# Turning the sums of 15 groups with a transposing DMA on 16-bit planes

## What was changed

The transposes of groups 0 to 14 leave TensorE. ScalarE copies `yT` into two planes of 16-bit integers (the low and the high halves of each 32-bit word), issues one transposing DMA from `planes` to `turned_planes` on its own queue, and copies the turned planes back into 32-bit words `z`. VectorE reads `z` in SBUF where it read `turned` in PSUM. The constants that place the steps move; the last group is still turned by TensorE.

```diff
-TURN_AFTER = 4
-STATS_AFTER = 7
-ROOT_AFTER = 9
-NORM_AFTER = 10
-STORE_AFTER = 18
+PLANES_AFTER = 4
+TURN_AFTER = 5
+JOIN_AFTER = 8
+STATS_AFTER = 9
+ROOT_AFTER = 11
+NORM_AFTER = 12
+STORE_AFTER = 20
...
+        planes = sb("planes", [P, 2, ROWS], U16)
+        turned_planes = sb("turned_planes", [P, 2 * BLOCKS, F], U16)
+        z = sb("z", [P, BLOCKS * F])
...
+        def halves_of(words):
+            return words[:, :].bitcast(U16).rearrange("p (r h) -> p h r", h=2)
...
+            def split_planes(g):
+                act.wait_ge(weighed, g + 1)
+                if g:
+                    act.wait_ge(planes_turned, 16 * g)
+                act.activation(planes[:, :, :], halves_of(yT), ACT.Copy).then_inc(planes_made, 1)
+
+            def turn(g):
+                act.wait_ge(planes_made, g + 1)
+                if g:
+                    act.wait_ge(z_made, g)
+                act.dma_start_transpose(turned_planes[:, :, :], planes[:, :, :]).then_inc(planes_turned, 16)
+
+            def join_planes(g):
+                act.wait_ge(planes_turned, 16 * (g + 1))
+                if g:
+                    act.wait_ge(rows_made, BLOCKS * g)
+                act.activation(halves_of(z), turned_planes[:, :, :], ACT.Copy).then_inc(z_made, 1)
...
                 split_tile(t)
+                for done in epilogue_of(t, PLANES_AFTER):
+                    split_planes(done)
+                for done in epilogue_of(t, TURN_AFTER):
+                    turn(done)
+                for done in epilogue_of(t, JOIN_AFTER):
+                    join_planes(done)
                 for done in epilogue_of(t, ROOT_AFTER):
...
                 if g:
-                    vec.wait_ge(sums_turned, g)
+                    vec.wait_ge(planes_made, g)
...
-                return (turned if g < GROUPS - 1 else half_turned(b // (BLOCKS // 2)))[:, b * F:(b + 1) * F]
+                return (z if g < GROUPS - 1 else half_turned(b // (BLOCKS // 2)))[:, b * F:(b + 1) * F]
...
                 for done in epilogue_of(t, STATS_AFTER):
-                    vec.wait_ge(sums_turned, done + 1)
+                    vec.wait_ge(z_made, done + 1)
...
             for t in range(TILES - LAST):
                 products(t)
-                for done in epilogue_of(t, TURN_AFTER):
-                    turn(*WHOLE[done])
```

More of the change, by code:

```diff
@@ L7 @@
 F32R = mybir.dt.float32r
+U16 = mybir.dt.uint16
 ALU = mybir.AluOpType
@@ L170, in resnorm_program @@
         weighed = sem("weighed")
+        planes_made = sem("planes_made")
+        planes_turned = sem("planes_turned")
+        z_made = sem("z_made")
         sums_turned = sem("sums_turned")
@@ L411, in _ @@
             join(*first)
-            vec.wait_ge(sums_turned, unit(*first[:2]) + 1)
+            vec.wait_ge(sums_turned, 1)
             statistics(*first)
@@ L417, in _ @@
             join(*second)
-            vec.wait_ge(sums_turned, unit(*second[:2]) + 1)
+            vec.wait_ge(sums_turned, 2)
             statistics(*second)
@@ L501, in turn @@
             def turn(g, b0, b1):
[L502 to L506, removed]
+                pe.wait_ge(half_joined, unit(0, b0) + 1)
+                if b0 == 0:
                     pe.wait_ge(consts_loaded, CONSTS)
-                elif b0 == 0:
-                    pe.wait_ge(rows_made, g * BLOCKS)
-                to = turned if g < GROUPS - 1 else half_turned(unit(0, b0))
+                to = half_turned(unit(0, b0))
                 for b in range(b0, b1):
```

## What the kernel has to compute

```python
def reference(x, adj, L0_gnn_W):          # x 8192x128, adj 8192x8192, W 128, all float32
    return _layernorm(x + adj @ (x * L0_gnn_W), axis=-1)

def _layernorm(x, axis=-1, eps=1e-05):
    m = jnp.mean(x, axis=axis, keepdims=True)
    v = jnp.var(x, axis=axis, keepdims=True)
    return (x - m) / jnp.sqrt(v + eps)
```

## Baseline

| what | before |
|---|---|
| median of 3 runs | 721.21 us (720.82 to 721.86) |
| profiled execution, its own time | 720.53 us |
| profiled execution, span | 718.6 us |
| PE busy | 711.5 us (99%) |
| DVE busy | 649.5 us (90%) |
| ACT busy | 516.3 us (72%) |
| granted TensorE clock, mean | 0.999 of full speed |
| moved by DMA | 281.64 MB, mean 392 GB/s |
| chain that ended last | PE 98%, DMA 1% |

### Profiler output for the unedited kernel

How to read it: one execution, slowest core, us unless ns; L and a number is a source line. 1 busy time by engine, 2 the same in 40 slices (tenths; PEclk the granted TensorE clock), 3 DMA queues, 4 the chain that set the end, 5 groups by cost and what they waited for, 6 DMA issues and landing times.

```text
span 718.6 us, 8315 instructions
## 1 busy us (share of the span) xinstructions
PE 711.5 (99%) x3182; PEld 587.8 (82%) x3182; DVE 649.5 (90%) x585; ACT 516.3 (72%) x364; POOL 41.5 (6%) x20
## 2 busy tenths in 40 slices
PE   8999999999999999999999999999999999999997
PEld 6788888888888888888888888888888888888886
DVE  6898898888888888999999999999999999999897
ACT  7898777777777776777776767676767677767672
POOL 0112111111112200000000000000000000000000
PEclk9999999999999999999999999999999999999999
DMA  9999999999999999999999999999999999999950
GB/s 333 417 419 421 427 425 427 421 427 426 426 426 425 427 426 425 353 418 385 383 416 391 404 405 385 402 399 392 411 407 388 400 411 364 420 403 376 427 223 16
DMA packets 49144, 281.64 MB, mean 392 GB/s; under 512 B 5584, under 2 KB 6352, under 8 KB 19408
## 3 DMA queue, kind: packets, MB, share of 16 engines
q1 hardware_dynamic: 48816, 280.78, 96.1%
q10 hardware_dynamic: 288, 0.33, 0.1%
HBM read 276.89 MB, written 4.19 MB: 391 GB/s over the span
## 4 chain that ended last, share of the span: by engine, by line
PE 98%; DMA 1%; DVE 0%; SPq 0%; ACT 0%; issue 0%; DVEq 0%
PE sums L447 32%; PE sums L455 32%; PE sums L442 32%; PE turned L513 1%; DMA raw<-head_l 1%; PE sums L497 0%; PE sums L491 0%; PE sums L488 0%; DVE a_lo L328 0%; ACT a_hi L277 0%; DVE yT L348 0%; DVE stats L358 0%; PE sums L513 0%; SPq L226 0%; SPq L216 0%
## 5 line engine op out<-in xcount | busy, mean ns | idle before, releaser
L328 DVE TENSOR_TENSOR a_lo<-raw,a_hi 128x2048 fp32r<-128x2048 f32 (+2 forms) x286 | 586.7, 2071 | 61.1 <-ACT a_hi L277 58.2
L277 ACT ACTIVATE a_hi<-raw 128x2048 fp32r<-128x2048 f32 (+1 forms) x326 | 497.8, 1539 | 180.4 <-PE sums L447 161.1
L442 PE MATMUL sums<-a_hi,x_hi 128*128 128x512 f32 x1012 | 275.0, 391 | 0.0
L447 PE MATMUL sums<-a_lo,x_hi 128*128 128x512 f32 x1012 | 273.4, 390 | 0.4 <-DVE a_lo L328 0.4
L455 PE MATMUL sums<-a_hi,x_lo 128*128 128x512 f32 x1012 | 270.7, 389 | 0.0
L447 PEld LDWEIGHTS sums<-a_lo,x_hi 128*128 128x128 f32 x1012 | 190.0, 188 | 41.4 <-DVE a_lo L328 2.1
L455 PEld LDWEIGHTS sums<-a_hi,x_lo 128*128 128x128 f32 x1012 | 190.0, 188 | 39.7
L442 PEld LDWEIGHTS sums<-a_hi,x_hi 128*128 128x128 f32 x1012 | 189.0, 188 | 39.9 <-ACT a_hi L277 0.8
L317 POOL TENSOR_TENSOR x_lo<-x_sb,x_hi 128x512 fp32r<-128x512 f32 x16 | 41.3, 2578 | 209.2 <-ACT x_hi L265 209.2
L390 DVE TENSOR_SCALAR o_sb<-turned,moments,rstd 128x128 f32<-128x128 f32 x62 | 21.1, 399 | 0.0
L286 ACT ACTIVATE root<-moments,eps 128x4 f32<-128x4 f32 (+1 forms) x17 | 5.1, 297 | 16.1 <-DVE moments L363 16.1
(11 more groups left out here) (36 smaller groups left out, 41.2 us busy)
## 6 DMA issues: line engine op xcount, KB each, us to landing
raw<-adj_l SPq DMA_DIRECT2D x232, 1024.0 KB, 8.5
raw<-adj_l SPq DMA_DIRECT2D x40, 512.0 KB, 14.6
x_res<-xT_l SPq DMA_DIRECT2D x16, 256.0 KB, 8.1
raw<-head_l SPq DMA_DIRECT2D x15, 256.0 KB, 5.7
x_sb<-x_l SPq DMA_DIRECT2D x15, 256.0 KB, 14.3
out_l<-o_sb SPq DMA_DIRECT2D x15, 256.0 KB, 3.6
raw<-head_l ACTq DMA_DIRECT2D x1, 256.0 KB, 3.2
x_sb<-x_l SPq DMA_DIRECT2D x1, 192.0 KB, 3.2
```

The lines of the kernel that those rows point to most:

```text
L277: act.activation(hi_of(t, cs), raw[:, t % RAW, cs], ACT.Copy).then_inc(hi_made, 1)
L328: vec.tensor_tensor(lo_of(t, cs), raw[:, t % RAW, cs], hi_of(t, cs).bitcast(F32), ALU.subtract).then_inc(lo_made, 1)
L442: pe.matmul(sums[:, bank], x_hi[:, k, c * F:(c + 1) * F], hi_of(t, c), start=(k == 0 and c == 0), stop=False)
L447: mm = pe.matmul(sums[:, bank], x_hi[:, k, c * F:(c + 1) * F], lo_of(t, c), start=False, stop=(t == final and c == CHUNKS - 1))
```

## Timing with the edit

Change in run time: +23.3%.

The changed kernel takes 898.8 us in the median of six runs against 721.0 us before. The ratio takes only the two fastest of the six (884.3 and 893.3 us), as the other four lie more than 1.5% above the fastest, the profiled one among them; it is 1.2327 (95% interval 1.2295 to 1.2358): slower by 23%. The profiled execution took 897.9 us, its span 896.1 us.

What follows compares the result with a forecast made beforehand. TensorE was taken to bound the kernel; 6.9 us of turns saved over 15 groups, with copies, transfer and added bytes expected to be absorbed, gave 714.6 us, range 713.4 to 732.

Steps and rivals of the forecast that it cites:

- TensorE bounds the kernel, and turning 15 groups costs it 15 x 0.46 = 6.9 us: TensorE, 98% of the chain: four transposes and slower products behind them cost about 0.46 us a group, 6.9 us removed.
- ScalarE takes the two copies within its slack: ScalarE: two added copies a group, about 0.96 us each; one copy in a tile is absorbed by about 3 us lead.
- ScalarE comes to the join 8.2 us after the issue: ScalarE's order: join three tiles (8.2 us) after the issue, with about 3 us of lead over TensorE left.
- 256 KB should land in time: Transposing transfer: lands before the join, judged by a 256 KB store's 3.6 us and a residual load's 8.2 us.
- 256 KB more every ten tiles are only 10 GB/s: DMA queues: about 10 GB/s added to a mean of 397; best slices show 427, eight loaded tiles in reserve.
- The strongest way to the other side: ScalarE held at issue or join: at 13 us per transfer, TensorE stands 30 us in all, 744 us; slower given 0.37.

## Review

### Why the prediction was wrong

The main cause of the slowdown is that the transposing transfer, sent on a second queue beside the loads of adj, landed 21.7 us after its issue, while ScalarE, which works in order, came to the join (its copy of the turned planes back into `z`) after 8.7 us and stood there, so that TensorE ran out of the high parts `a_hi` that ScalarE makes. Two runs show it from two sides: with the join of all groups but one placed five tiles later the kernel took 746.4 us in place of 898.8, and with the transfer moved into the loads' queue, join untouched, it landed in 8.9 us and the kernel took 746.9.

Point by point:

- **TensorE bounds the kernel, and turning 15 groups costs it 15 x 0.46 = 6.9 us.** Right. With a plain copy in the transfer's place the kernel took 714.3 us against 721.1 beside it, 6.8 us less. (The forecast of 714.6 us lies 0.3 us above 721.2 less 6.9, for which no reason is given.)
- **ScalarE takes the two copies within its slack.** Right in that same run. They took 1.06 and 1.36 us, where 0.96 was estimated.
- **ScalarE comes to the join 8.2 us after the issue, and works about 3 us ahead of TensorE, so that a short stand is swallowed.** Right: ScalarE reached the join after 8.7 us, and of the stand of 14.0 us in one epilogue 10.96 came through to TensorE.
- **256 KB should land in time, since a store of that size lands in 3.6 us and a residual load in 8.2.** This step failed. It landed after 21.7 us. Bytes alone were the wrong measure: the transfer goes in about a thousand packets of 256 bytes, a plain copy of the same bytes in about 144 (2,448 of the queue, less the 288 that it had before the change, over 15), and that copy landed in 6.1 us. With the loads left out the transposing transfer landed in 4.1 us.
- **256 KB more every ten tiles are only 10 GB/s.** This step failed too. The same bytes in a plain copy cost nothing that shows, but the transposing transfer held up the loads. With the join five tiles later, where ScalarE stood long only for the last transfer (12.6 us), it waited 97.4 us for loads (13.9 before), and some 20 us of the time remained, an estimate: 746.4 less the 714.3 of the plain copy and about 12 for that last stand. With the transfer added to the kernel before and nothing waiting for its data, four runs took 748.2 to 794.0 us. In the changed kernel all queues together moved only 99 GB/s from 398 to 409 us, behind one issue, against a mean of 397 before, but there this stayed hidden: from 300 to 860 us its trace has no wait of ScalarE for a load, since TensorE stood long enough for them to catch up.
- **The strongest way to the other side was ScalarE held at the join, at 13 us a transfer and 744 us.** The mechanism was the one that came; its size was taken far too low (13 us for a landing that took 21.7), and the greater chance, 0.58, went to faster. It also left out what a stand brings with it: the granted clock fell to 0.50 (1.2 GHz) while TensorE was idle, and the passes of four products behind the 15 stands took 1.5 to 3.0 us more each time.

The sum with measured terms: 714.3 us for the work, 145.7 us of TensorE standing for the high part, some 35 us of slow passes behind the stands, together about 895; the profiled execution took 897.9.

Why the company of the loads makes 4.1 us into 21.7 is shown in the main. With the join five tiles later the two queues went packet against packet from 403 to 419 us, 893 of the transfer for 887 of the loads, some 55 of each in a microsecond, and that transfer landed after 24.1 us. At this pace 1,056 packets need about 19 us and 144 about 3; these are estimates from that row, and each landing is some 3 to 5 us longer. In the loads' own queue 1,049 packets under 512 bytes went within 4 us. The Trainium skill, page "DMA: Bandwidth & Descriptors", section "Queues, rings and completion order", says that each engine serves its queues in turn, a packet from each; the row of 893 for 887 agrees.

In the changed kernel the turns show from 410 to 416 us only, 313 small packets for 278. Not explained are the 477 for 135 from 398 to 400 us and the crawl behind them until 408 us, in which neither queue moved much; for a late landing the crawl is not needed, as the 24.1 us came without it. No run sent a plain copy in packets of 256 bytes, so the number of packets and the transposing itself are not told apart.

The Trainium skill, page "Advanced Engine Details and Errata", section "X-Bar Transpose (TRN2)", holds that transposing transfers are as fast as regular ones. The 4.1 us without loads, beside 3.6 us for a residual load of the same size there, come near that. Beside the loads the measurement says otherwise, 21.7 us against 6.1 for a plain copy, and it decides.

### What to carry to other kernels

Cost a transfer also by its packets and by what shares the engines with it, not by its bytes alone: look for how many packets a queue sends, and whether another queue keeps the engines full. An in-order engine that feeds the bottleneck should meet a transfer's semaphore only after the loaded landing time, not the quiet one; here five more tiles of distance to the join were worth 152 us. When a removed cost is small (6.9 us) and the replacement adds a wait on a busy engine's path, ask first what one late landing costs, with the slow clock behind it.

### What was unexpected of the hardware

A transposing transfer of 256 KB on a second queue held up the loads as they held it up: loads of 1 MB that landed in a median 8.1 us before (300 to 620 us) took 20.7 in the changed kernel (300 to 860 us), the wait behind earlier loads included. In the loads' own queue the same transfer did less harm: with the join where the change has it, loads landed in 9.4 us over the run and the transfer in 8.9; with the join five tiles later, in 12.5 and 14.7, at 727.7 us for the kernel. The queue from which the transfer is issued mattered as much as when it was waited for.
